# Graph network on one core: the centred bias of the mean layers goes into PSUM by a ScalarE copy, and one root serves six pairs of tiles

## What was changed

`before` starts each half of a pair's product with a bfloat16 product of ones and a three-part bias, and the two float32 products add onto it. `after` keeps the centred bias in float32 on all partitions (`wide["bb0"]`, `wide["bb1"]`), ScalarE copies it into the PSUM bank (`seed`) once the square of the pair two before is done, and all products of the pair add onto what stands there (`start=False`); a product with zeros writes each bank once at the start. One root serves a group of six pairs instead of three (`G`), so `scale` comes 13 steps after the load instead of 10 (`SC`), the ring `u` has 12 buffers instead of 6, and stores and residual loads come three steps later. In the edge stage both halves of the wide biases are centred and only `b1` is split into three parts.

```diff
@@ -106,11 +106,11 @@
         w_sb = {n: keep(n + "_sb", [P, 2, D], F32) for n in ("w1", "w2", "wt0", "wt1")}
-        bias3 = {n: keep(n + "_3", [P, D], BF16) for n in ("b1", "bb0", "bb1")}
+        bias3 = {n: keep(n + "_3", [P, D], BF16) for n in ("b1",)}
         lng_sb = keep("lng_sb", [P, 2], F32)
...
         wide = {n: keep(n + "_wide", [P, (1 if n[0:4] == "beta" else 2) * D], F32)
-                for n in ("g0", "beta0", "g1", "beta1", "b2")}
+                for n in ("g0", "beta0", "g1", "beta1", "b2", "bb0", "bb1")}
         lane_of = {side: keep(f"lane_of_{side}", [P, NT], F32) for side in ("dst", "src")}
@@ -137,11 +137,11 @@
         crowded_tiles(nc, "B", "src", EC, crowd, iota, lane_of, row_of, rows[0:MR + N, :], 0, banks)
-        mean_block(nc, "B", N, PAIRS, TAIL, iota, ident, ones16, eps, w_sb["wt0"], bias3["bb0"],
+        mean_block(nc, "B", N, PAIRS, TAIL, iota, ident, ones16, eps, w_sb["wt0"], wide["bb0"],
                    wide["g0"], wide["beta0"], lane_of["src"], row_of["src"], rdeg, h2_rows, rows[0:MR + N, :], None, y_rows, psum)
...
         crowded_tiles(nc, "C", "src", EC, crowd, iota, lane_of, row_of, rows, N, banks)
-        mean_block(nc, "C", N, PAIRS, TAIL, iota, ident, ones16, eps, w_sb["wt1"], bias3["bb1"],
+        mean_block(nc, "C", N, PAIRS, TAIL, iota, ident, ones16, eps, w_sb["wt1"], wide["bb1"],
                    wide["g1"], wide["beta1"], lane_of["src"], row_of["src"], rdeg, y_rows, rows, x1_rows, out, psum)
@@ -165,13 +165,13 @@
         keys, pre, total, entry, tile = e["keys"], e["pre"], e["total"], e["entry"], e["tile"]
-        names = ("b1", "bb0", "bb1")
+        names = ("b1",)
         raw = {n: sb(n + "_raw", [P, D]) for n in names}
...
         centred = [(w_sb[n][:, f, :], f"{n}_{f}") for n in ("wt0", "wt1") for f in range(2)]
-        centred_biases = [(raw[n][:, :], n) for n in ("bb0", "bb1")]
+        centred_biases = [(wide[n][:, f * D:(f + 1) * D], f"{n}_{f}") for n in ("bb0", "bb1") for f in range(2)]
         sums = {n: sb("sums_" + n, [P, 6]) for _, n in centred + centred_biases}
@@ -292,9 +292,9 @@
         sets += [(wide[n][:, j * D:(j + 1) * D], a[n].partition_broadcast(P))
-                 for n, j in (("b2", 0), ("b2", 1), ("g0", 0), ("g0", 1), ("beta0", 0), ("g1", 0), ("g1", 1),
+                 for n, j in (("bb0", 0), ("bb0", 1), ("bb1", 0), ("bb1", 1), ("b2", 0), ("b2", 1), ("g0", 0), ("g0", 1), ("beta0", 0), ("g1", 0), ("g1", 1),
                               ("beta1", 0))]
-        CLEARED_BY_DVE = 3 + 3 + 2
+        CLEARED_BY_DVE = 1 + 3 + 2
 
@@ -1217,11 +1217,11 @@
 
-def mean_block(nc, name, N, K, TAIL, iota, ident, ones16, eps, w, bias, g_wide, b_wide, lane_of, row_of, rdeg,
+def mean_block(nc, name, N, K, TAIL, iota, ident, ones16, eps, w, bias_wide, g_wide, b_wide, lane_of, row_of, rdeg,
                own_rows, table, residual_rows, result, psum):
...
     last_layer = residual_rows is not None
-    R, G = 6, 3
+    R, RU, G, SC = 6, 12, 6, 13
     WIDE = D if last_layer else D + 1
@@ -1242,7 +1242,8 @@
         rs = ring("rs", 2, [P, 2 * G])
-        u = ring("u", R, [P, 512])
+        u = ring("u", RU, [P, 512])
+        zero = sb("zero", [P, 512], BF16)
         v = ring("v", 2, [P, 512])
@@ -1266,6 +1267,9 @@
         z_done = sem("z_done")
+        zeroed = sem("zeroed")
+        opened = sem("opened")
+        seeded = sem("seeded")
         ss_set = sem("ss_set")
@@ -1303,9 +1307,9 @@
                 if last_layer:
-                    in_order(K, [(0, load), (9, load_residual), (15, store)])
+                    in_order(K, [(0, load), (12, load_residual), (18, store)])
                 else:
-                    in_order(K, [(0, load), (14, store)])
+                    in_order(K, [(0, load), (17, store)])
                 for m in range(R):
@@ -1348,13 +1352,17 @@
                     pe.wait_ge(ht_ready, k + 1)
-                    wait(pe, ss_done, k - 1)
+                    pe.wait_ge(seeded, k + 1)
                     for j in range(2):
-                        part = z_ps[k % 2][:, j * D:(j + 1) * D]
-                        pe.matmul(part, ones16[:, :], bias[:, :], start=True, stop=False)
                         for f in range(2):
-                            last = pe.matmul(part, ht[k % 2][:, f, j, :], w[:, f, :], start=False, stop=(f == 1))
+                            last = pe.matmul(z_ps[k % 2][:, j * D:(j + 1) * D], ht[k % 2][:, f, j, :], w[:, f, :],
+                                             start=False, stop=True, skip_group_check=True)
                     last.then_inc(z_done, 1)
+
+                pe.wait_ge(zeroed, 1)
+                for b in z_ps:
+                    last = pe.matmul(b[:, :], ones16[:, :], zero[:, :], start=True, stop=True)
+                last.then_inc(opened, 1)
 
@@ -1396,11 +1404,18 @@
 
+                def seed(k):
+
+                    wait(act, ss_done, k - 1)
+                    act.activation(z_ps[k % 2][:, :], bias_wide[:, :], ACT.Copy).then_inc(seeded, 1)
+
                 act.wait_ge(ss_set, 2)
-                in_order(K, [(4, ht_out), (SC + 1, silu), (7, root), (6, square)])
+                act.wait_ge(opened, 1)
+                in_order(K, [(4, ht_out), (SC + 1, silu), (7, root), (6, square), (4, seed)])
 
...
             def _(dve):
+                dve.memset(zero[:, :], 0.0).then_inc(zeroed, 1)
                 for m in range(2):
@@ -1437,9 +1452,9 @@
 
-                    wait(dve, v_ready, k - R + 1)
+                    wait(dve, v_ready, k - RU + 1)
                     dve.wait_ge(z_done, k + 1)
-                    dve.tensor_tensor(u[k % R][:, :], z_ps[k % 2][:, :], g_wide[:, :], ALU.mult).then_inc(u_ready, 1)
+                    dve.tensor_tensor(u[k % RU][:, :], z_ps[k % 2][:, :], g_wide[:, :], ALU.mult).then_inc(u_ready, 1)
 
@@ -1457,7 +1472,7 @@
                         m = 2 * (k % G) + j
-                        last = dve.scalar_tensor_tensor(out=v[k % 2][:, half], in0=u[k % R][:, half],
+                        last = dve.scalar_tensor_tensor(out=v[k % 2][:, half], in0=u[k % RU][:, half],
                                                         scalar=rs[k // G % 2][:, m:m + 1], in1=b_wide[:, :],
```

## The program it belongs to

```python
def _gnn_layer(x, row, col, W, b, g, beta):
    agg = jax.ops.segment_sum(x[col], row, num_segments=n)
    deg = jnp.maximum(segment_sum(ones, row), 1.0)[:, None]
    h = (x + agg / deg) @ W.T + b
    mu = jnp.mean(h, axis=-1, keepdims=True)
    var = jnp.mean(jnp.square(h - mu), axis=-1, keepdims=True)
    hn = (h - mu) * jax.lax.rsqrt(var + EPS) * g + beta
    return jax.nn.silu(hn)

h = jnp.maximum(_layernorm(x, axis=-1), 0.0)
x = x + _L0_gnn_ref(h, ...)                       # gated layer
h = jnp.maximum(_layernorm(x, axis=-1), 0.0)
x = x + _gnn_layer(_gnn_layer(h, row, col, W0, b0, g0, beta0), row, col, W1, b1, g1, beta1)
```

## The kernel as it stood

| | us |
|---|---|
| time, median of 3 | 3043.68 (3041.69 to 3047.65) |
| profiled execution, its own time | 3045.25 |
| its span | 3043.4 |
| TensorE busy | 2707.6 (89%) |
| VectorE busy | 2435.1 (80%) |
| ScalarE busy | 2334.6 (77%) |
| GpSimd busy | 1921.9 (63%) |

### Profiler output for the unedited kernel

One profiled execution on the slowest core, in us unless ns is written; L12 is line 12 of the kernel. 1 busy time (PEld: TensorE's weight loads), 2 busy tenths in 40 slices (PEclk: granted clock), 3 DMA queues, 4 the chain that ended last, 5 costly groups with the idle time before them and its releaser, 6 DMA issues. The chain is left out here.

```text
span 3043.4 us, 57819 instructions
## 1 busy us (share of the span) xinstructions
PE 2707.6 (89%) x15007; PEld 2226.3 (73%) x15009; DVE 2435.1 (80%) x8469; ACT 2334.6 (77%) x5452; POOL 1921.9 (63%) x1812
## 2 busy tenths in 40 slices
PE   5677661699999999999999699999999799999997
PEld 2344431588888888888888588888887588888886
DVE  7878860477777777777777588888888599999998
ACT  0466661488888888888888488888888488888888
POOL 7777777655555555555553566666663688888883
PEclk8888785799999999999999899999999799999999
DMA  5233331245445445455454466666664589888886
GB/s 148 79 121 123 112 124 44 91 161 167 162 159 167 161 162 166 159 164 165 160 165 140 143 206 208 201 202 201 203 205 154 181 285 286 282 285 282 284 284 215
DMA packets 315653, 548.22 MB, mean 180 GB/s; under 512 B 80377, under 2 KB 83238, under 8 KB 315201
## 3 DMA queue, kind: packets, MB, share of 16 engines
q1 hardware_dynamic: 233654, 438.90, 43.7%
q0 software_dynamic: 78400, 103.31, 12.1%
q10 hardware_dynamic: 3274, 2.32, 0.3%
HBM read 389.65 MB, written 231.70 MB: 204 GB/s over the span
## 5 line engine op out<-in xcount | busy, mean ns | idle before, releaser
L1321 POOL DMA_INDIRECT C_nb<-rows,row_of_src x392 | 506.5, 1292 | 120.3 <-issue 105.5
L1321 POOL DMA_INDIRECT B_nb<-rows,row_of_src x392 | 395.3, 1008 | 227.1 <-PE psum L1335 156.5
L1025 POOL DMA_INDIRECT mb<-rows,row_of_dst x392 | 398.9, 1018 | 128.0 <-issue 120.1
L1032 POOL DMA_INDIRECT slots_src<-entry_src,places_src x196 | 200.0, 1020 | 387.0 <-DVE places_src L1210 384.0
L1064 PE MATMUL psum<-w_sb,ht 128*128 128x256 f32 x1568 | 394.6, 381 | 0.0
L1356 PE MATMUL psum<-wt_sb,C_ht 128*128 128x256 f32 x1568 | 392.8, 380 | 0.0
L1356 PE MATMUL psum<-wt_sb,B_ht 128*128 128x256 f32 x1568 | 392.8, 380 | 0.0
L1082 PE MATMUL psum<-w_sb,r 128*128 128x256 f32 x1568 | 371.1, 380 | 3.3 <-ACT r L1125 3.3
L1082 PEld LDWEIGHTS psum<-w_sb,r 128*128 128x128 f32 x1568 | 283.0, 190 | 34.2 <-ACT r L1125 3.8
L1064 PEld LDWEIGHTS psum<-w_sb,ht 128*128 128x128 f32 x1568 | 270.4, 192 | 43.7 <-issue 0.3
L1356 PEld LDWEIGHTS psum<-wt_sb,C_ht 128*128 128x128 f32 x1568 | 267.5, 191 | 45.5
(11 more groups left out here) (234 smaller groups left out, 7152.4 us busy)
## 6 DMA issues: line engine op xcount, KB each, us to landing
xb<-in_x_dram SPq DMA_DIRECT2D x195, 256.0 KB, 2.8
x_rows<-x1b SPq DMA_DIRECT2D x195, 256.0 KB
rows<-h2b SPq DMA_DIRECT2D x195, 256.0 KB
B_hb<-rows SPq DMA_DIRECT2D x195, 256.0 KB, 4.4
rows<-B_y SPq DMA_DIRECT2D x195, 256.0 KB, 3.2
C_hb<-rows SPq DMA_DIRECT2D x195, 256.0 KB, 4.2
C_xb<-x_rows SPq DMA_DIRECT2D x195, 256.0 KB, 3.8
out_dram<-C_res SPq DMA_DIRECT2D x195, 256.0 KB, 4.4
```

Source lines behind the costliest of these rows:

```text
L1025: pool.indirect_dma_start(out=mb[k % MR][:, j, :], out_offset=None, in_=msg_rows, in_offset=bass.IndirectOffsetOnAxis(ap=row_of[:, 2 * k + ...
L1032: pool.indirect_dma_start(out=slots, out_offset=bass.IndirectOffsetOnAxis(ap=places[:, n:n + 1], axis=0), in_=entry[:, n, :], in_offset=No ...
L1321: pool.indirect_dma_start(out=nb[k % R][:, j, 0:D], out_offset=None, in_=table, in_offset=bass.IndirectOffsetOnAxis(ap=row_of[:, 2 * k + j ...
```

## A guess before measuring

The prediction took TensorE to bound both mean layers, with VectorE and the gathers nearly full in layer C. Its sum was 3043.7 - 33 (layer B) - 8 (layer C) + 3 (drain) = 3006 us, 8 times in 10 between 2985 and 3033.

## Measured

Run time went down by 0.72%.

The changed kernel takes 3021.68 us (3020.35 to 3023.13), the kernel before 3042.88 us in the same comparison: ratio 0.9928, 95% interval 0.9910 to 0.9945, or 21 us less. The forecast was 3006 us, 37 us less.

A forecast was written before the change was run, and what follows sets the result against it.

The forecast's parts named there:

- TensorE bounds both layers, and two bias products less are worth 0.22 us per pair: Mean layers B and C: TensorE sets the pace at 3.26 us per pair; without the bias products 3.04 us remain.
- The copy takes 0.60 us: ScalarE, mean layers: the added 512-wide copy costs 0.60 us per pair, by the nearest row of the profile.
- ScalarE has room, at most 2.95 us of work against 3.04, so its bursts cost only 0.04 us per pair: ScalarE, mean layers: about 96% full, with 2.6 us of table loads every sixth pair, giving back 0.04 us per pair.
- the strongest way to the other side: Both layers: TensorE waits for ScalarE's square, copy, product chain with bursts; 3.32 us per pair, about 3070 us; slower had 0.08.
- Layer B was to save 33 us: Layer B: pace falls to about 3.08 us per pair, 0.17 us less over 195 pairs, 33 us.
- Layer C can gain little, since VectorE (3.22 us busy per pair) and the gathers (3.18 us) are nearly full: 8 us: Layer C: from 3.26 to 3.2 us per pair at best; 0.04 us per pair taken, 8 us in all.
- The longer pipeline costs 3 us of drain: Both layers together: three pairs more before scaling add about 3 us of drain.
- The three terms of the sum: Whole kernel: layer B's saving of 33 us, layer C's of 8 us, and 3 us of added drain.

## Looking back

### Why the prediction was right in direction and range, and what it mis-sized

The kernel became 21 us faster, where 37 were forecast. The main cause of the measured outcome: TensorE's work per pair fell from 3.25 to 3.03 us in both mean layers, but behind every root ScalarE now falls so far behind that TensorE loses 0.97 us once in six pairs, 0.16 us per pair, and three quarters of the gain are lost. With the copy left out altogether the kernel took 2978 us instead of 3022: layer B then ran without this loss, at 3.035 us per pair, and layer C at 3.122, where VectorE's own work stops it.

- **TensorE bounds both layers, and two bias products less are worth 0.22 us per pair.** Right. With the copy and its bias left out, the trace shows 3.035 us per pair in layer B, against 3.256 before.
- **The copy takes 0.60 us.** Right: 602 ns.
- **ScalarE has room, at most 2.95 us of work against 3.04, so its bursts cost only 0.04 us per pair.** This is the step that failed, by its size. The load was as low as that (2.88 us per pair in layer B, 2.90 in C), but the loss is 0.16 us per pair. The mechanism had been named as the strongest way to the other side (square, copy, product, with the table loads in one burst), but it was sized from ScalarE's average load. The right sum goes over the burst: from the root's table load to the second copy after it ScalarE works 6.8 us without a pause (2704.72 to 2711.50 in the trace), and the products start 0.14 us later, 6.92 us after the table load began, while TensorE needs 6.07 us for two pairs: 0.85 us too late. In the trace the starts of the products are then 3.11, 3.82 and 3.10 us apart instead of 3.03. The same sum fits the other kernels. With the copy made into a buffer that nobody waits for, the products need only the second square, 6.14 us after the table load: 6.14 + 0.14 - 6.07 = 0.21 us, and the late step was 3.28 us, 0.25 over. Without any copy that square ends after 5.48 us, and TensorE never waited. Layer B was to save 33 us and saved about 0.060 x 195 = 12.
- **Two runs show that it is the burst and the copy's place in it.** With the same copy made into a buffer that nobody waits for, ScalarE did as much work, but layer B went from 3.196 to 3.088 us per pair; without the copy it was 3.035. So in layer B two thirds of the loss are the wait for the copy itself, one third the time it takes on ScalarE. With one root for twelve pairs each burst cost the same in layer B and there were half as many: 3.114 us.
- **The two parts need each other.** The copy with a root for every three pairs took 3105 us, 2% above the kernel before, with ScalarE busy 98.5%; the root for six pairs alone took 3048 us, 0.12% above it. Only together do they gain 0.7%.
- **Layer C can gain little, since VectorE (3.22 us busy per pair) and the gathers (3.18 us) are nearly full: 8 us.** The sum was near, 0.058 x 195 = 11 us, but for a reason that does not hold. Layer C runs at 3.193 us, under the 3.22 that was taken as VectorE's need, and is held there by ScalarE's bursts as layer B is. A busy share of 99% was read as a need. But rows of an engine with work in its queue overlap: without the copy the one-hot row grew from 419 to 510 ns while the pace per pair became quicker, and a one-hot row of 0.54 us was followed by the start of the next after 0.34. From start to start VectorE's work is 3.11 us per pair. The need shows as a pace when nothing else limits: 3.122 us without the copy, with VectorE alone in the chain of waits, and 3.030, TensorE's own pace, when the residual addition is left out too. So VectorE's floor is real, but 0.1 us lower than it was put. The gathers' 3.18 us were no floor: without the copy they ended some 7.8 us before TensorE summed their rows, and their rows shrink from 1.26 to 1.01 us when the addition goes.
- **The longer pipeline costs 3 us of drain.** Near: the kernel with only the longer group was 4 us slower than the kernel before.

The three terms of the sum were thus -33, -8 and +3 us; measured are -12, -11 and +4, which gives -19 against the 21 us less that the kernel took. (Over the whole layers, from the first one-hot matrix to the last, the traces show -13.5 and -13.8 us.) The misses in the layers hardly cancel, 21 us one way and 3 the other. The time lies inside the range, 2985 to 3033, because the range was wide enough for a loss four times the one that was put in; and layer C came near its figure by luck, since another limit than the one named held it.

The Trainium skill, "ScalarE activation tables: per-element evaluation and per-set limits", section "What a function is on this engine", says that two functions of different sets are one table load of 1283 ns apart. The trace agrees: each load is 1283 ns, and the root starts 0.01 us behind it. The Trainium skill, "ScalarE: Activation LUTs", section "What ACT_TABLE_LOAD costs", adds some 1380 ns of drain to every switch, 2.66 us in all. The trace shows no such drain: silu ends at 2704.70 us, the load runs from 2704.72 to 2706.00, the root starts at 2706.01. A switch costs 1.3 us here, and the measurement decides.

### What to carry to other kernels

Where work is moved from a full engine to one that has room, do not compare averages: add up the in-order work of the receiving engine across its worst burst (table loads, roots, whatever comes once in a group) and compare it with the time that the full engine needs for as many steps as there are buffers between them (two banks here, so two pairs). A step that a product must wait for (a seed written into its accumulator) should not stand behind such a burst with only two banks between. A busy share near 100% names a suspect, not a floor; take its work from start to start of its rows, and leave one of its operations out before you count on it.

### What the runs showed of the hardware

A gather that GpSimd issues took 1.32 us in layer C of the kernel before, 1.16 us in the changed one, 1.26 us with the copy left out, and 1.01 us once VectorE's addition of two SBUF tensors was left out as well; in layer B, with no such addition, it is 1.00 to 1.03 us in these kernels. Load of the transfers is not the reason: their share was 0.93 both with the addition and without it. The Trainium skill, "SBUF — State Buffer", section "Who interferes with whom", says that a VectorE instruction with two SBUF inputs contends with a GpSimd instruction that reads SBUF. The runs agree as far as the addition goes; but `scale` and the one-hot comparison, which read two SBUF tensors too, run in layer B beside gathers of 1.00 us. The stretch does not need a full VectorE: with the copy and one root for three pairs VectorE was busy 93.6% in layer C and the gathers took 1.13 us, while without the copy it was busy 93.6% in layer B too and they took 1.01. Why the addition stretches them and the others do not stays open.
